# A two-layer expert kernel on one core: first layer reordered by readiness, zero fill moved to ScalarE, the shared expert given PSUM banks of its own

## The chip, the cores and the metric

The kernel runs on one core of a Trainium2 chip. The metric is the device time of one execution in microseconds (us). Each version is executed several times and the median counts; beside that stands one profiled execution, whose trace is what this document reads.

## What is computed

```python
x = x + first_layer(layernorm(x), token_ids, ctx)      # x: 1024 tokens of 256 numbers, float32
x = x + second_layer(layernorm(x), router_w, e_bias, w_up, w_down, shared_up, shared_down)

def first_layer(h, token_ids, W):                      # 4 experts of 256 x 256
    e = min(clip(token_ids, 0, 12499) // 3125, 3)      # the expert is fixed by the token's id
    return (silu(h @ W[e].T) * (h @ W[e].T)) @ W[e].T

def second_layer(h, ...):                              # 16 experts, 2 chosen for each token
    s = sigmoid(h @ router_w.T);  t = s + e_bias       # groups of 4 experts: the 2 best groups stay
    i = the two best experts of t in the groups that stay;  w = s[i] / sum(s[i])
    routed = sum over i of w * relu(h @ w_up[i])**2 @ w_down[i]
    return routed + relu(h @ shared_up)**2 @ shared_down
```

## The kernel before

The tokens are handled in 8 tiles of 128 rows. Every engine has its own hand-written list of instructions, and semaphores order them against the other engines; an engine runs its list strictly in order, so an instruction that waits holds up everything written behind it on that engine.

First layer. DVE and PE sort the tokens by expert with small 0/1 products (`place_tokens`, `invert_tokens`). GpSimd (POOL) then gathers the 8 tiles of X from HBM in that order (L332). Sorted, a tile holds one expert or a few neighbouring ones, and 11 pairs of a tile and an expert cover them all; which expert a pair has is loaded into engine registers at run time (`pair_experts`, L229). For each pair PE runs `hidden` (L447), ACT a sigmoid and a square, DVE their product (`gate`, L835), PE `project` (L458), and DVE adds the result to X under a mask (`add_tokens`, L844). The norm ahead of it is made in four groups of tiles, 0, 1 to 2, 3 to 5 and 6 to 7: DVE takes the statistics (`norm_stats`), works out the reciprocal root in a chain of small instructions (`norm_start`, `norm_guess`, `norm_end`, `norm_shift`), and DVE or ACT applies it (`apply_norm`); PE transposes the normed tile (`transpose_x1`). The weights W1 of a pair are copied inside SBUF by DMA from the SP queue, six pairs ahead.

Between the layers. When a tile of X is final, POOL takes its mean off (L342), PE transposes it (`transpose_x2`) and multiplies it with the router (`route`); SP writes it to a table in HBM. From the logits DVE picks groups and experts (`choose_groups`, `choose_experts`), PE counts ranks (`rank_rows`), DVE turns the ranks into places (`place_rows`), and PE inverts them (`invert_rows`). Then POOL gathers 16 tiles of rows XS (L354). PE fills the time of the choice with the shared expert: eight blocks of `shared_up_block` (L479), two per 128 of its width and half of the tokens, and `shared_down_tile` (L490), one per tile.

Second layer. 31 pairs of a row tile and an expert: `slot_up` (L527), ACT relu, DVE square (`slot_act`), `slot_down` (L535), DVE adds under a mask into Y (`add_rows`, L943). POOL scatters each finished tile of Y to HBM (L368). When all have landed they are read back, DVE weighs and adds them to X and also adds the shared expert (`add_shared`, L850), and POOL scatters the 8 result tiles to the output (L373).

The PSUM banks are T0/T1 for transposes, H0/H1 for the up products, Y0/Y1 for the down products of both layers and the shared expert, M0 (`COUNT`) and M1 (`LOGIT`) for counting, logits and ranks. Y is set to zero by four POOL memsets after the first layer's norms.

Of the kernel before, what the change touches and what calls it, by code (L numbers as in the profile page):

```python
# [8 lines left out]
P = 128  # L9
# [18 lines left out]
SD_EARLY = 2  # L28


def build(nc, x, token_ids, ctx_w, router_w, e_bias, w_up, w_down, shared_up, shared_down, out):
    ctx = ExitStack()
    with ctx:
# [139 lines left out]
        W_BANKS = [H[0], H[1], YB[0], YB[1]]  # L173
        ROUTER = TB[1][:, 0:KB * E2]
# [17 lines left out]
        centred = sem("centred")  # L192
# [3 lines left out]
        y_ready, y_free = sem("y_ready"), sem("y_free")  # L196
        logits_ready, logits_scaled, scored = sem("logits_ready"), sem("logits_scaled"), sem("scored")
# [19 lines left out]
        Y_SHARED = NP1  # L217
        Y_SLOTS = NP1 + SD_EARLY

        def y_use(t):  # L220
            return Y_SHARED + t if t < SD_EARLY else Y_SLOTS + NP2 + t - SD_EARLY

# [17 lines left out]
        def _(sp):  # L240
# [7 lines left out]
            sp.dma_start(su[:], shared_up.rearrange("(k p) n -> p k n", p=P)).then_inc(su_in, 16)  # L248
            sp.dma_start(sd[:], shared_down.rearrange("(k p) n -> p k n", p=P)).then_inc(sd_in, 16)
# [4 lines left out]
            for n in range(NP1):  # L254
                if n == NW1:
                    e += pair_experts(mybir.EngineType.SP, e_reg1, NW1, NP1, NT - 1, E1 - 1)
                if n >= NW1:
                    sp.wait_ge(y_ready, n - NW1 + 1)
                sp.dma_start(W1[:, n % NW1, :], WT[:, bass.ds(e[n] * (KB * F1), KB * F1)]
                             ).then_inc(w1_in[n % NW1], 16)  # L260

            for t in range(NT):
                sp.wait_ge(centred, t + 1)
                sp.dma_start(table_t[:, t, :], XN[:, t, :]).then_inc(table_out, 16)
# [18 lines left out]
        def _(pool):  # L283
# [52 lines left out]
            pool.wait_ge(scaled1, len(LN1_GROUPS))  # L336
            for q in range(4):
                pool.memset(Y[:, q * NR * D // 4:(q + 1) * NR * D // 4], 0.0).then_inc(y_zero, 1)  # L338
            pool.wait_ge(xt_moved, NT)
            for t in range(NT):  # L340
# [37 lines left out]
        def _(pe):  # L378
# [23 lines left out]

            def transpose_router():
# [22 lines left out]
            def transpose_x2(t):  # L426
                pe.wait_ge(centred, t + 1)
# [44 lines left out]
            def shared_up_block(m):  # L472
                c, ib = divmod(m, SB)
                use = H_SHARED + m
# [3 lines left out]
                for kb in range(KB):  # L478
                    last = pe.matmul(H[use % 2][:], su[:, kb, ib * P:(ib + 1) * P],  # L479
                                     XT2[:, kb, c * CW:(c + 1) * CW], start=(kb == 0), stop=(kb == KB - 1))  # L480
                last.then_inc(h_ready, 1)

            def shared_down_tile(t):
                use = y_use(t)
# [3 lines left out]
                pe.wait_ge(y_free, use - 1)  # L488
                for ib in range(SB):
                    last = pe.matmul(YB[use % 2][:, 0:D], GS[:, c * SB + ib, j * P:(j + 1) * P], sd[:, ib, :],  # L490
                                     start=(ib == 0), stop=(ib == SB - 1))
                last.then_inc(y_ready, 1)
# [69 lines left out]
            project(4)  # L562
            for t in range(*LN1_GROUPS[3]):
                transpose_x1(t)
# [6 lines left out]
            project(NP1 - 1)  # L571
            for t in range(5, NT):
# [29 lines left out]
        def _(act):  # L602
# [4 lines left out]

            def apply_norm(group, t):
                act.wait_ge(scaled1, group + 1)
# [50 lines left out]
            nc.scalar.activation(RT[:], ROUTER.rearrange("p (k e) -> p k e", k=KB), ACT.Copy).then_inc(rw_saved, 1)  # L660
            save_xt1(0)
# [6 lines left out]
            for t in range(*LN1_GROUPS[2]):  # L668
                apply_norm(2, t)
            for t in range(*LN1_GROUPS[2]):  # L670
                save_xt1(t)
            gate(3)
            gate(4)
            for t in range(*LN1_GROUPS[3]):
                apply_norm(3, t)
            gate(5)
            for t in range(*LN1_GROUPS[3]):
                save_xt1(t)
# [16 lines left out]
        def _(dve):  # L695
# [91 lines left out]
            def norm_start(t0, t1):  # L787
# [3 lines left out]
                link(V.tensor_scalar(var[:, cs], mv[:, cs, 1], EPS, None, ALU.add))  # L791
# [55 lines left out]
            def add_shared(t):  # L847
                use = y_use(t)
                dve.wait_ge(y_ready, use + 1)
                V.scalar_tensor_tensor(out=X[:, t * D:(t + 1) * D], in0=YB[use % 2][:, 0:D],  # L850
                                       scalar=rstd_squared[:, t:t + 1], in1=X[:, t * D:(t + 1) * D],
                                       op0=ALU.mult, op1=ALU.add).then_inc(y_free, 1)
# [108 lines left out]
            norm_shift(*LN1_GROUPS[0])  # L961
# [13 lines left out]
            norm_means(*LN1_GROUPS[2])  # L975
# [91 lines left out]
```

## Time and profile before

| | |
|---|---|
| median of 3 runs | 142.54 us (141.48 to 142.66) |
| the profiled execution: its time / its span | 142.68 us / 140.4 us |
| busy share PE, DVE, POOL, ACT | 75%, 61%, 47%, 32% |
| mean granted clock of PE | 0.897 of 2.4 GHz |

The span runs from the first to the last instruction of the trace; 2.28 us of the profiled execution's time lie outside of it. PE is the matmul engine, PEld its weight loads, DVE VectorE, ACT ScalarE, POOL GpSimd, SP the engine that issues most DMAs; a q behind an engine's name is its sequencer, which handles registers and waits. The granted clock is 1.00 at 2.4 GHz and 0.50 at 1.2 GHz.

### The profile page before, as it was taken

How to read it: one execution, taken by the hardware profiler on the slowest of the kernel's cores; microseconds unless marked ns; L12 is line 12 of the kernel's file. 1: busy time of each engine (PE TensorE's matmuls, PEld its weight loads, DVE VectorE, ACT ScalarE, POOL GpSimd, SP SyncE). 2: the span in 40 equal slices, each digit the busy share in tenths (PEclk: the TensorE clock that was granted, in tenths of full speed). 3: DMA queues.
4: the chain of work that ended last, by engine and by line, in shares of the span. 5: the costliest groups of instructions: out<-in, count | busy, mean ns of one | idle time of the engine just before them, and what ended most of it. 6: DMA issues, size and time to landing. Idle time of an engine off the chain costs nothing.

```text
span 140.4 us, 2495 instructions
## 1 busy us (share of the span) xinstructions
PE 105.2 (75%) x579; PEld 81.4 (58%) x579; DVE 86.1 (61%) x299; ACT 44.9 (32%) x115; POOL 65.5 (47%) x91
## 2 busy tenths in 40 slices
PE   0560759595799979999988709999999999995000
PEld 0540538384699966445446508998888886884000
DVE  2656792745766586960988522676778784279700
ACT  4150152736253421357533301565523230000000
POOL 7257720004986450000017877877747751117850
PEclk9997557999999995599999995999999999999755
DMA  2879920312359998000003864667665631298330
GB/s 80 280 267 310 334 84 0 116 39 87 137 151 302 355 391 303 4 0 0 0 0 104 247 178 148 173 207 258 231 224 195 219 116 37 71 313 326 114 110 2
DMA packets 13901, 22.86 MB, mean 163 GB/s; under 512 B 2096, under 2 KB 8640, under 8 KB 13888
## 3 DMA queue, kind: packets, MB, share of 16 engines
q1 hardware_dynamic: 10528, 12.22, 25.3%
q0 software_dynamic: 3360, 10.49, 23.4%
q8 instruction: 5, 0.08, 0.3%
q14 instruction: 8, 0.07, 0.2%
HBM read 11.56 MB, written 4.19 MB: 112 GB/s over the span
## 4 chain that ended last, share of the span: by engine, by line
PE 54%; DVE 16%; DMA 9%; issue 8%; POOL 3%; DVEq 2%; ACT 2%; POOLq 1%; SPq 0%
PE Y L535 11%; PE H L527 10%; PE H L479 10%; PE Y L458 6%; PE H L447 6%; PE T L413 5%; DMA X<-in_x,token_of 3%; PE Y L490 3%; DMA ctx_raw<-in_ctx 3%; DVEq L229 2%; POOL out L373 2%; DMA XS<-routed 2%; PE M L468 2%; DMA routed<-Y,dest 2%; DVE at_lane L921 2%
## 5 line engine op out<-in xcount | busy, mean ns | idle before, releaser
L354 POOL DMA_INDIRECT XS<-table,source x16 | 16.1, 1007 | 25.3 <-DVE source L929 20.7
L535 PE MATMUL Y<-WD,AT 128*128 (+1 forms) x62 | 20.5, 413 | 3.8 <-DVE AT L936 3.6
L368 POOL DMA_INDIRECT routed<-Y,dest x16 | 15.8, 988 | 10.1 <-POOLq L364 4.0
L527 PE MATMUL H<-XST,W 128*128 (+1 forms) x124 | 19.9, 284 | 0.3 <-issue 0.3
L527 PEld LDWEIGHTS H<-XST,W 128*128 128x128 f32 x124 | 16.9, 195 | 3.0 <-issue 1.8
L943 DVE SCALAR_TENSOR_TENSOR Y<-Y,mask 128x256 f32 (+1 forms) x31 | 15.0, 484 | 5.7 <-PE Y L535 2.8
L479 PE MATMUL H<-XT,su 128*128 128x512 f32 x32 | 17.4, 699 | 0.0
L447 PE MATMUL H<-XT,W 128*128 (+1 forms) x88 | 14.1, 310 | 1.6 <-issue 1.6
L490 PE MATMUL Y<-sd,GS 128*128 128x256 f32 x64 | 14.7, 383 | 0.7 <-issue 0.6
L447 PEld LDWEIGHTS H<-XT,W 128*128 128x128 f32 x88 | 12.5, 216 | 3.0 <-issue 2.8
L490 PEld LDWEIGHTS Y<-sd,GS 128*128 128x128 f32 x64 | 11.9, 190 | 3.7 <-issue 2.3
L458 PE MATMUL Y<-W,G 128*128 128x256 f32 x44 | 11.8, 391 | 2.7 <-DVE G L835 2.7
L413 PE MATMUL T<-ident,XN 128*128 128x128 f32 x32 | 6.9, 312 | 8.3 <-DVE XN L818 6.5
L653 ACT ACTIVATE R<-H 128x128 f32<-128x128 f32 x31 | 8.6, 277 | 13.1 <-PE H L527 12.4
L535 PEld LDWEIGHTS Y<-WD,AT 128*128 128x128 f32 x62 | 9.8, 198 | 4.9 <-DVE AT L936 4.4
L373 POOL DMA_INDIRECT out<-X,token_of x8 | 8.1, 1008 | 8.1 <-DVE X L1040 6.6
L936 DVE TENSOR_TENSOR AT<-R 128x128 f32<-128x128 f32 x31 | 9.1, 295 | 4.4 <-ACT R L653 3.5
L479 PEld LDWEIGHTS H<-XT,su 128*128 128x128 f32 x32 | 7.0, 226 | 8.0 <-issue 8.0
L332 POOL DMA_INDIRECT X<-in_x,token_of x8 | 8.2, 1022 | 6.1 <-DVE token_of L748 4.0
L338 POOL MEMSET Y<- 128x1024 f32 x4 | 3.6, 948 | 14.9 <-DVE shift L814 14.9
L625 ACT ACTIVATE XST<-T 128x256 f32<-128x256 f32 x16 | 6.0, 383 | 13.7 <-PE T L413 13.0
L413 PEld LDWEIGHTS T<-ident,XN 128*128 128x128 f32 x32 | 4.2, 153 | 10.4 <-DVE XN L818 6.9
(154 smaller groups left out, 154.7 us busy)
## 6 DMA issues: line engine op xcount, KB each, us to landing
W<-WU SPq DMA_DIRECT2D x31, 128.0 KB
W<-WT SPq DMA_DIRECT2D x11, 256.0 KB, 2.6
WU<-in_L_ffn_w_up POOLq DMA_DIRECT2D x1, 2048.0 KB, 11.7
WD<-in_L_ffn_w_down POOLq DMA_DIRECT2D x1, 2048.0 KB, 14.6
XS<-routed SPq DMA_DIRECT2D x8, 256.0 KB, 4.1
ctx_raw<-in_ctx SPq DMA_DIRECT2D x2, 512.0 KB, 4.1
table<-XN SPq DMA_DIRECT2D x8, 128.0 KB, 7.3
su<-in_L_ffn_shared_up SPq DMA_DIRECT2D x1, 512.0 KB, 6.2
```

The lines of the kernel that those rows point to most:

```text
L354: pool.indirect_dma_start(XS[:, r, :], None, table, bass.IndirectOffsetOnAxis(ap=source[:, r:r + 1], axis=0), bounds_check=TOKENS - 1, oob ...
L368: pool.indirect_dma_start(routed, bass.IndirectOffsetOnAxis(ap=dest[:, r:r + 1], axis=0), Y[:, r * D:(r + 1) * D], None, bounds_check=ROWS ...
L373: pool.indirect_dma_start(out_rows, bass.IndirectOffsetOnAxis(ap=token_of[:, t:t + 1], axis=0), X[:, t * D:(t + 1) * D], None, bounds_chec ...
L413: last = pe.transpose(b[:, kb * P:(kb + 1) * P], rows[:, kb * P:(kb + 1) * P], ident[:])
L447: last = pe.matmul(H[n % 2][:, b * P:(b + 1) * P], W1[:, n % NW1, kb * F1 + b * P:kb * F1 + (b + 1) * P], XT[:, bass.ds(n * D - e * D + kb ...
L458: last = pe.matmul(YB[n % 2][:, 0:D], G[:, n % 2, b * P:(b + 1) * P], W1[:, n % NW1, b * F1:(b + 1) * F1], start=(b == 0), stop=(b == 1))
L479: last = pe.matmul(H[use % 2][:], su[:, kb, ib * P:(ib + 1) * P], XT2[:, kb, c * CW:(c + 1) * CW], start=(kb == 0), stop=(kb == KB - 1))
L490: last = pe.matmul(YB[use % 2][:, 0:D], GS[:, c * SB + ib, j * P:(j + 1) * P], sd[:, ib, :], start=(ib == 0), stop=(ib == SB - 1))
L527: last = pe.matmul(H[use % 2][:, 0:P], W2[:, n % NW2, kb * F2:(kb + 1) * F2], XST[:, bass.ds(n * D - e * D + kb * P, P)], start=(kb == 0), ...
L535: pe.matmul(YB[use % 2][:, 0:D], AT[:, n % 2, :], WD[:, bass.ds(e * D, D)], start=True, stop=True).then_inc(y_ready, 1)
L936: V.tensor_tensor(AT[:, n % 2, :], R[:, n % 2, :], R[:, n % 2, :], ALU.mult).then_inc(a_ready, 1)
L943: V.scalar_tensor_tensor(out=Y[:, at], in0=YB[use % 2][:, 0:D], scalar=mask2[:, n:n + 1], in1=Y[:, at], op0=ALU.mult, op1=ALU.add).then_in ...
```

## The change

On PE the place of each token is inverted after one weight transpose instead of two. After the router's transpose twelve products that nobody reads (`warm_up`) are added. In the first layer `project(0)` moves ahead of `hidden(1)`, and the transposes of tiles 3 to 7 are spread between the pairs. DVE takes over the application of the norm for tiles 3 and 6, drops the first group's unused shift, and takes the mean off the last tile in place of POOL. ACT writes the zeroes of Y, in four instructions, ahead of the first tile's work. SP issues the loads of the shared weights `su`, `sd` after the first six copies of W1.

Between the layers half of the first up block goes into the gap that the last tile leaves (`shared_up_begun`), and four blocks instead of five stand ahead of the ranks; the inversion stands behind the sixth block instead of the seventh. The shared expert's down products get the banks M0 and M1 and semaphores of their own. In the second layer PE loads all 31 pair registers in one batch, and the second shared down tile stands behind the first `slot_up`. DVE loads 6 pair registers ahead of the pairs and the other 25 in batches of 5 behind pairs 0, 5, 10, 15 and 20; the first two `add_shared`, `steps_of_tiles` and `weigh` go behind pairs 0, 1, 2 and 16.

```diff
+            def warm_up():
+                for i in range(WARM_UP):
+                    pe.matmul(COUNT[:], ones[:], at_lane1[:, 0:CT, :].rearrange("p j n -> p (j n)"),
+                              start=True, stop=True)
...
+            def shared_up_begun(m):
+                c, use = m // SB, H_SHARED + m
+                pe.wait_ge(su_in, 16)
+                pe.wait_ge(xt_saved, NT + CT * (c + 1))
+                pe.wait_ge(h_free, use - 1)
+                shared_up_part(m, 0)
...
             place_tokens()
             transpose_w(0)
-            transpose_w(1)
             invert_tokens()
-            transpose_w(2)
-            transpose_w(3)
+            for m in range(1, E1):
+                transpose_w(m)
             transpose_router()
+            warm_up()
...
             transpose_x1(2)
+            project(0)
             hidden(1, e[1])
-            project(0)
             hidden(2, e[2])
             project(1)
-            for t in range(*LN1_GROUPS[2]):
-                transpose_x1(t)
+            transpose_x1(3)
+            project(2)
+            transpose_x1(4)
             hidden(3, e[3])
-            project(2)
+            transpose_x1(5)
             hidden(4, e[4])
             project(3)
             hidden(5, e[5])
+            transpose_x1(6)
+            transpose_x1(7)
             project(4)
...
             project(NP1 - 1)
+            shared_up_begun(0)
...
-            for m in range(5):
+            shared_up_block(0, first=1)
+            for m in range(1, 4):
                 shared_up_block(m)
             rank_rows()
+            shared_up_block(4)
             shared_up_block(5)
+            invert_rows()
             shared_up_block(6)
-            invert_rows()
             shared_up_block(7)
             shared_down_tile(0)
...
-            e = pair_experts(mybir.EngineType.PE, e_reg2, 0, 12, NR - 1, E2 - 1)
-            shared_down_tile(1)
-            e += pair_experts(mybir.EngineType.PE, e_reg2, 12, NP2, NR - 1, E2 - 1)
+            e = pair_experts(mybir.EngineType.PE, e_reg2, 0, NP2, NR - 1, E2 - 1)
...
                     slot_up(n, e[n])
+                if n == 0:
+                    shared_down_tile(1)
...
-            for t in range(SD_EARLY):
-                add_shared(t)
-            weigh()
-            e = pair_experts(mybir.EngineType.DVE, e_reg2, 0, NP2, NR - 1, E2 - 1)
-            steps_of_tiles()
-            dve.wait_ge(y_zero, 4)
+            e = pair_experts(mybir.EngineType.DVE, e_reg2, 0, EARLY_PAIRS, NR - 1, E2 - 1)
+            dve.wait_ge(y_zero, ZERO_PARTS)
...
                 add_rows(n, e[n])
+                if n < SD_EARLY:
+                    add_shared(n)
+                if n == SD_EARLY:
+                    steps_of_tiles()
+                if n % 5 == 0 and len(e) < NP2:
+                    e += pair_experts(mybir.EngineType.DVE, e_reg2, len(e), min(len(e) + 5, NP2), NR - 1, E2 - 1)
+                if n == NR:
+                    weigh()
```

## Rows read from the trace of the kernel before

**Rows 1.** Windows by stage: length, busy PE, PEld, DVE, ACT, POOL, clock, DMA, GB/s.

```profile
14.45:37.47 23.02, 16.68 (x84) 13.18 (x85) 14.35 (x66) 9.95 (x26) 7.24 (x9) 0.82 0.30 105
37.47:50.29 12.82, 12.82 (x92) 11.91 (x93) 8.01 (x22) 5.21 (x15) 8.09 (x8) 1.00 0.86 276
50.29:54.49 4.20, 3.17 (x23) 2.88 (x22) 3.20 (x14) 1.15 (x3) 1.84 (x2) 0.86 1.04 393
54.49:66.05 11.56, 11.56 (x25) 4.88 (x25) 6.72 (x43) 5.22 (x9) 0.00 (x0) 0.75 0.09 31
71.91:84.33 12.42, 7.47 (x34) 5.06 (x34) 7.91 (x25) 2.76 (x7) 8.70 (x9) 0.99 0.51 150
84.33:99.50 15.17, 15.17 (x98) 13.46 (x99) 9.07 (x24) 7.67 (x24) 11.51 (x13) 0.90 0.65 198
99.50:118.05 18.55, 18.32 (x110) 14.57 (x109) 14.55 (x38) 5.35 (x19) 10.73 (x11) 1.00 0.52 180
118.05:140.40 22.35, 10.37 (x48) 8.51 (x46) 9.76 (x22) 0.00 (x0) 9.05 (x9) 0.81 0.43 147
```

**Rows 2.** The same view on the stretches at the lower clock, inside their edges.

```profile
12.50:22.50 10.00, 5.85 (x23) 4.76 (x24) 7.00 (x37) 2.41 (x6) 4.86 (x5) 0.50 0.60 205
...
53.50:60.00 6.50, 6.50 (x11) 3.33 (x12) 5.11 (x37) 1.54 (x3) 0.00 (x0) 0.50 0.32 116
...
84.50:87.25 2.75, 2.75 (x10) 2.38 (x11) 0.55 (x2) 0.66 (x2) 2.14 (x3) 0.50 0.54 177
```

**Rows 3.** Timeline of the front: start us, us, instruction, idle before it.

```profile
4.82 1.28 DVE L741 TENSOR_TENSOR at_lane<-lane,lo 128x512 bf16<-128x512 f32 x2
...
6.67 0.41 PE L390 MATMUL T<-what,at_lane 128*128 128x16 bf16 x8
...
15.52 0.43 DVE L779 BATCH_NORM_STATS2 stats<-X 128x6 f32<-128x256 f32 x1 [0.72 <-DMA X<-in_x,token_of]
...
18.47 0.41 DVE L818 TENSOR_SCALAR XN<-X,mv,rstd 128x256 f32<-128x256 f32 x1
```

**Rows 4.** The line of the X gathers: from issue to landing.

```profile
DMA to landing us min/median/max: 2.7/3.5/4.4
```

**Rows 5.** Chain that ended last, 14 to 40 us: start us, us, what.

```profile
20.50 2.07 PE H L447 x8
22.57 0.96 PE Y L458 x4
...
26.14 1.58 ACT XN L610 x3
...
37.47 1.15 PE H L447 x8
```

**Rows 6.** Chain that ended last, 48 to 84 us.

```profile
54.49 11.56 PE H L479 x20
...
66.83 0.43 DVE cand L907
...
80.17 2.91 DVEq L229
```

**Rows 7.** Timeline of DVE: the end of the choice.

```profile
61.33 0.42 DVE L890 TENSOR_TENSOR_SCAN chosen_to<-same_token,chosen 128x128 bf16<-128x128 f32 x1
```

**Rows 8.** Line of the register loads, by sequencer: ns min/median/max.

```profile
L229 SPq TENSOR_LOAD <-e_reg x5: 727/1825/2952, 8.5 to 91.2; - x5
L229 PEldq TENSOR_LOAD <-e_reg x3: 870/1509/2187, 8.5 to 76.1; - x3
L229 DVEq TENSOR_LOAD <-e_reg x2: 1537/2304/3070, 9.5 to 80.0; - x2
```

**Rows 9.** Windows: the stretch of weigh, columns as in the first group.

```profile
78.46:80.17 1.71, 1.41 (x11) 1.20 (x12) 1.54 (x7) 0.75 (x3) 1.31 (x2) 1.00 0.83 261
```

**Rows 10.** Timeline of POOL: the last gather of a row tile.

```profile
92.87 1.00 POOL L354 DMA_INDIRECT XS<-table,source  x1 [0.30 <-issue]
```

**Rows 11.** Costliest groups of the page: DVE's add of a pair.

```profile
L943 DVE SCALAR_TENSOR_TENSOR Y<-Y,mask 128x256 f32 (+1 forms) x31 | 15.0, 484 | 5.7 <-PE Y L535 2.8
```

More of the change, by code:

```diff
@@ L173, in build @@
         W_BANKS = [H[0], H[1], YB[0], YB[1]]
+        SHARED = [COUNT, LOGIT]
         ROUTER = TB[1][:, 0:KB * E2]
@@ L335, in _ @@
                     bounds_check=TOKENS - 1, oob_is_err=False).then_inc(x_in[t], 16)
[L336 to L338 removed]
             pool.wait_ge(xt_moved, NT)
[L340 removed]
+            for t in range(NT - 1):
                 pool.wait_ge(mean_ready, t + 1)
@@ L477, in shared_up_block @@
                 pe.wait_ge(h_free, use - 1)
-                for kb in range(KB):
-                    last = pe.matmul(H[use % 2][:], su[:, kb, ib * P:(ib + 1) * P],
-                                     XT2[:, kb, c * CW:(c + 1) * CW], start=(kb == 0), stop=(kb == KB - 1))
+                shared_up_part(m, 0)
+            def shared_up_block(m, first=0):
+                c, use = m // SB, H_SHARED + m
+                pe.wait_ge(su_in, 16)
+                pe.wait_ge(xt_saved, NT + CT * (c + 1))
+                pe.wait_ge(h_free, use - 1)
+                for kb in range(first, KB):
+                    last = shared_up_part(m, kb)
                 last.then_inc(h_ready, 1)
             def shared_down_tile(t):
-                use = y_use(t)
                 c, j = divmod(t, CT)
@@ L606, in save_w, with zero_rows @@
                                      ).then_inc(w_saved, 1)
+            def zero_rows(part):
+                w = NR * D // ZERO_PARTS
+                nc.scalar.activation(Y[:, part * w:(part + 1) * w], thresholds[:, 0:1].broadcast_to([P, w]), ACT.Copy,
+                                     scale=0.0).then_inc(y_zero, 1)
             def apply_norm(group, t):
-                act.wait_ge(scaled1, group + 1)
+                act.wait_ge(scaled1, group)
                 nc.scalar.activation(XN[:, t, :], X[:, t * D:(t + 1) * D], ACT.Identity, bias=shift[:, t:t + 1],
@@ L660, in _ @@
             nc.scalar.activation(RT[:], ROUTER.rearrange("p (k e) -> p k e", k=KB), ACT.Copy).then_inc(rw_saved, 1)
+            for part in range(ZERO_PARTS):
+                zero_rows(part)
             save_xt1(0)
@@ L667, in _ @@
             gate(2)
[L668 to L671, printed above, removed]
+            apply_norm(2, 4)
+            save_xt1(3)
+            apply_norm(2, 5)
+            save_xt1(4)
             gate(3)
+            save_xt1(5)
             gate(4)
-            for t in range(*LN1_GROUPS[3]):
-                apply_norm(3, t)
+            apply_norm(3, 7)
             gate(5)
-            for t in range(*LN1_GROUPS[3]):
-                save_xt1(t)
+            save_xt1(6)
+            save_xt1(7)
             for n in range(6, NP1):
@@ L790, in norm_start @@
                 then(V.tensor_scalar(minus_half_var[:, cs], mv[:, cs, 1], EPS, -0.5, ALU.add, ALU.mult))
-                link(V.tensor_scalar(var[:, cs], mv[:, cs, 1], EPS, None, ALU.add))
+                then(V.tensor_scalar(var[:, cs], mv[:, cs, 1], EPS, None, ALU.add))
+                if centred_here is not None:
+                    t = centred_here
+                    V.tensor_scalar(XN[:, t, :], X[:, t * D:(t + 1) * D], mv[:, t, 0:1], None, ALU.subtract
+                                    ).then_inc(last_centred, 1)
+                settle()
                 link(V.tensor_scalar(guess[:, cs], var[:, cs].bitcast(I32), 1, None, ALU.arith_shift_right))
@@ L981, in _ @@
             norm_shift(*LN1_GROUPS[2])
+            apply_norm(3)
+            gate(2)
             add_tokens(1, e[1])
-            gate(2)
             for t in range(*LN1_GROUPS[3]):
```

67 lines of the change are left out of this document (38 added, 29 removed).

## The prediction

> **What bounds the kernel now.** I read the windows by stage first, then the chain that ended last, then the timeline where the chain changes engine. The windows [rows 1] cut the span into stages of different limits. From 37.47 to 50.29 us PE is busy for all of the 12.82 us at the full clock: there only less PE work would help, and the change leaves that work as it is. The same holds from 84.33 to 99.50. But PE is idle for 6.3 of the 23.02 us ahead of 37.47, for 5.0 of the 12.42 us from 71.91 to 84.33, and it runs at 1.2 GHz from about 12.4 to 22.6, from 53.4 to 60.1 and from 84.2 to 87.5 [rows 2]. These three places are what the change touches; each clock loss lies in or behind a stretch in which PE did little.
>
> The chain says what PE waits for. In the front a norm group waits for the pair ahead of it: `hidden(1)` runs from 20.50 to 22.57, `project(0)` only behind it, and the three norms of the next group start at 26.14 [rows 5]. Between the layers the choice of experts is done at 61.33 + 0.42 = 61.75 [rows 7], but the ranks wait behind five up blocks, 54.49 to 66.05, and DVE goes on with `cand` at 66.83 [rows 6]. Ahead of the row pairs DVE loads 31 registers in 2.91 us with nothing beside it [rows 6]. The last 22.35 us [rows 1] start with the last scatter of Y; no step of them gets shorter, and I cost the tail at nothing, with 0.2 either way. Its cover is that six shared tiles, 10.37 us of PE, fit into it; the new banks keep two of them in flight as before.
>
> **Part 1, the first layer (until the last project, 50.29).** (a) The inversion of places runs at 6.67, behind two weight transposes, though the lanes are there at 4.82 + 1.28 = 6.10 [rows 3]. Behind one transpose it starts at about 6.15: 0.5 us off every gather. The fourth weight transpose, and so the first W1 copy, come about 0.5 later. I cost that at nothing, as the first `hidden` stands well behind it; without that cover it is +0.5. (b) The statistics of tile 2 wait for its gather until 15.52 [rows 3]; gathers land 2.7 to 4.4 us after their issue [rows 4], and `su` and `sd` no longer share the DMA engines then. At the median of 3.5 it would gain 0.9, but the statistics of tile 1 (0.43) stand right ahead: I take 0.4 (0 to 0.7). The norm of tile 1, ended at 18.47 + 0.41 = 18.88 [rows 3], is then there at 18.0. (c) `project(0)` now follows the two transposes, at about 18.8. At 1.2 GHz it takes some 1.75 (0.96 was mostly at the full clock [rows 5]), so `hidden(1)` ends at 20.55 + 2.07 = 22.6, as before, but the add of pair 0 and the root chain of tiles 3 to 5 are then no longer behind it. Before, project's end at 23.53 was followed by 2.61 us of chain until 26.14 [rows 5]; now only `gate(1)` with its two activations (an estimate of 1.1) and five of the eleven small steps (1.0) are left: 24.7, and DVE norms tile 3 itself in 0.41: 25.1. ACT had it at 26.14 + 1.58/3 = 26.7, so 1.6 is gained. (d) From there to `hidden(6)` at 37.47 [rows 5] the kernel before took 10.7. The new DVE list has 22 instructions until tile 6 is normed, at the mean of 14.35/66 = 0.217 us [rows 1] 4.8; ACT's norm of tile 7 (0.53), one gate (0.42), `project(4)` (0.9) and the copy (0.4) add 2.3: 7.1. PE's own work there (five transposes, three hidden, three project, an estimate of 6.7) just fits. So `hidden(6)` starts at 25.1 + 7.1 = 32.2, **5.3 us earlier**.
>
> Costs hidden here: the zeroes by ACT (four of 1024 columns; an estimate of 1.05 each from ACT's 0.6 for 512, 4.2 in sum, against 3.6 on POOL) end at about 14.5, when the first tile's copy is due; at 1.3 each the copy is 1.0 late, which the norm of tile 1 at 18.0 still covers. The twelve unread products lie in PE's idle time ahead of 14.45. I do not count on them to hold the clock: PE has one tile's work until 18 and falls to 1.2 GHz with or without them. If they hold it, `project(0)` and `hidden(1)` give back 1.9. Ends for this part: -7.2 with that clock, -1.7 if only (c) comes.
>
> **Part 2, from the last project to the inverted rows (50.29 to 71.91).** DVE takes the last tile's mean off in 0.41 instead of POOL, inside the root chain, so that the choice moves by little; I take 0.2 earlier, 61.55 for `chosen_to`. The five blocks are 20 instructions in 11.56 us, 5.6 of them at half clock: 8.75 at the full clock, 1.75 a block. Half a block (0.9) now goes into the gap, where PE is busy for 3.17 of 4.20 us at a mean clock of 0.86 [rows 1]. Denser work there should keep the clock. Then 3.5 blocks, 6.1 us from about 53.7, end at 59.8, ahead of the choice. From the blocks' end to `cand` it took 0.78 (66.05 to 66.83 [rows 6]); from 61.55 that gives 62.3: **4.5 us earlier**. Blocks 4 and 5 (3.5 us) end at about 66.2, ahead of the lanes (DVE's chain, unchanged, ends 4.8 behind `cand`), so the inversion ends at 67.4 instead of 71.91. Ends: -4.9 (choice 0.6 earlier), and -1.7: PE is now idle for about 1.2 ahead of the ranks, whose products are small; if the clock falls there, blocks 4 and 5 take 7.0, end at 69.7 and the inversion at 70.2.
>
> **Part 3, the row pairs (71.91 to 118.05, 46.14 us).** PE has one block more behind the inversion (1.75), one shared tile less (10.37/6 = 1.73 [rows 1]). Its registers come in one batch; the two of before ended at 76.1 + 2.19 = 78.3 [rows 8], 6.4 behind the inversion, and started with the pair list, which has not moved against it. Joined they end no later: I take 6.4, and 7.2 if the loads start only behind the last queued product. Two transposes, the copy and `slot_up(0)` then take about 1.6, the second shared tile 1.75, a transpose and `slot_up(1)` 0.7: the first `slot_down` at 10.4 behind the inversion, where it was at 12.42. DVE's 31 loads, the shared adds, `weigh` and the steps no longer hold it: it loads six registers behind the masks and is early. That is 2.0; and with PE idle for less than a microsecond at a time the clock should not fall, which gives back half of 3.2: 1.6.
>
> Against it stands what DVE now does between pairs. Up to the last transpose PE takes 1.1 per pair and DVE 0.77 (14.55/19 [rows 1]): two adds of 0.48, the steps (under 1.25, what lies between 83.08 and 84.33) and three batches of loads fit mostly into DVE's 6.1 idle us of the stretch; I take 0.6 for the steps. A batch of five: the two rows of DVE, 11 registers in 1.54 and 31 in 3.07 [rows 8], give 0.70 + 0.077 each, 1.08; it can run beside the add of 0.48 [rows 11], so 0.6 net. SP's shortest row is 0.73, which would be 0.25. Behind the last transpose PE takes about 0.95 per pair, and DVE has 4.0 us idle in 18.55. There `weigh` (1.71 [rows 9]) and two batches come, 2.9 in all; the banks let PE run ahead by about half a microsecond, so I take 1.8. Sum: -2.0 - 1.6 + 0.6 + 1.8 = **1.2 earlier**. Ends: -3.6 if all of it hides (more is shut out: the last gather is issued 20.96 behind the inversion [rows 10] and lands some 3 later, near 24, where PE wants that tile at about 24.6), +3.0 if all 6.6 is on the path.
>
> The Trainium skill, page "DMA: Bandwidth & Descriptors", section "Latency and other measured facts", gives a register load a floor of about 600 ns, which the compiler spreads by unrolling; it speaks against six batches in place of one. The constant of 0.70 above agrees with it. Were the floor a batch's whole cost, a batch would be 0.1 net and part 3 would give 2.2 instead of 1.2.
>
> **The rivals.** *The clock still falls between the layers.* For it: it fell there, and the new wait ahead of the ranks adds a thin stretch. In the old place it costs 1.4 (3.25 us of work by 60.1, the blocks end at 63.0), ahead of the ranks 2.8: 133 to 134.5 us, say 133.5. *DVE becomes the bound of the row pairs.* It has 31 times 0.77 and 6.6 more, 30.5, against PE's 34 of before; it decides where the extras bunch, at pairs 15 to 20. Price 4.2 over my value: 135.9. *The first layer does not get ahead*: each norm group still meets a late product, and only the 1.6 of (c) stays: 135.4. Against it: the DVE list has no wait on PE left that is not long done, by my times. *Slower than before:* PE stays at 1.2 GHz through the dense stretch of the first layer, 12.82 us becoming 25.6. Against it: the dense work brought the clock back at 22.6, at 60.1 and at 87.5. It decides from about 25 us more at the low clock (11.0 + 1.4 = 12.4 lost at half a microsecond each); with the whole stretch low 131.7 + 12.8 = 144.5.
>
> **How the numbers follow.** -5.3 - 4.5 - 1.2 = -11.0 on the profiled execution's 142.68 us gives **131.7 us**; that execution lies 0.14 above the median of 142.54. Chances: this forecast 0.52, clock between the layers 0.22, first layer 0.12, DVE bound 0.11, slower 0.03. The own ends of the forecast reach to about 128.3 (unread products that hold the clock, most of the loop hidden). The range, 128.3 to 136.3 us, takes in three rivals. A measurement of this kernel tells about 1% from no change. Faster by more 0.94, within 0.03, slower 0.03.
>
> **What would show it.** `hidden(6)` near 32, last project near 45, `cand` 12 us behind it instead of 16.5, the inversion 5 behind that, the first `slot_down` 10.4 behind the inversion with the clock at 1.00, pairs 15 to 21 stretched by some 2 us behind `weigh`, and 22.35 us from the last add to the end. The forecast fails if PE shows new idle time in front of the gates of pairs 1 to 4, if the clock is at 0.50 behind the last project, or if DVE shows no idle time over the row pairs.

## The result, and the profile after

The changed kernel takes 135.67 us (median of 4 runs) against 142.25 of the kernel before (141.48 to 142.66, 4 runs); the ratio is 0.9508, 95% interval 0.9411 to 0.9606. One of the four runs, at 158.25 us with a mean clock of 0.668, is left out of the ratio. The profiled execution took 135.93 us, with a span of 134.1 and a mean clock of 0.947; before, 142.68, 140.4 and 0.897. It is faster, by 6.75 us on the profiled executions where 11.0 were forecast.

First the windows by stage of the changed kernel (columns as in [rows 1]): from the first transpose of the first layer to `hidden(6)`, to the last project, to the end of the gap, to the choice, to the inverted rows, to the first `slot_down`, to the last transpose of a row tile, to the last add of a pair, and the tail.

```profile
13.87:31.68 17.81, 14.79 (x84) 12.33 (x85) 14.17 (x64) 8.98 (x24) 3.21 (x4) 0.90 0.61 214
31.68:44.74 13.06, 12.92 (x92) 11.75 (x91) 9.14 (x25) 5.21 (x15) 8.62 (x8) 1.00 0.80 258
44.74:48.28 3.54, 3.42 (x26) 2.70 (x25) 3.01 (x15) 1.15 (x3) 0.93 (x1) 1.00 1.04 394
48.28:55.13 6.85, 6.09 (x15) 2.40 (x14) 6.00 (x42) 4.68 (x9) 0.00 (x0) 1.00 0.32 114
55.13:61.34 6.21, 5.53 (x49) 3.23 (x50) 5.33 (x12) 2.99 (x5) 0.00 (x0) 1.00 0.00 0
61.34:71.98 10.64, 9.03 (x38) 5.86 (x38) 4.65 (x13) 3.75 (x8) 7.24 (x8) 1.00 0.49 148
71.98:87.62 15.64, 14.49 (x101) 12.62 (x99) 10.42 (x29) 8.32 (x26) 8.89 (x9) 1.00 0.67 189
87.62:111.55 23.93, 19.99 (x111) 16.42 (x110) 15.46 (x43) 5.14 (x19) 14.93 (x15) 0.93 0.44 154
111.55:134.10 22.55, 10.08 (x46) 8.24 (x44) 9.86 (x23) 0.00 (x0) 9.02 (x9) 0.84 0.43 146
```

`hidden(6)` comes at 31.68 where it came at 37.47, the last project ends at 44.74 where it ended at 50.29, and the rows are inverted at 61.34 where it was 71.91 [rows 1]: 10.6 us are won there. From 44.74 to 71.98 the granted clock is 1.00, in the place where it stood at 0.50 for 6.5 us [rows 2]. Then 4.1 are given back: the row pairs, from the inversion to the last add, take 50.2 us instead of 46.1. Of that the stretch behind the last transpose alone takes 23.93 us. In the kernel before the last transpose starts at 99.71, so the 18.55 of [rows 1] hold 0.21 us ahead of it, and the like stretch is 18.34:

```profile
99.71 0.38 PE L413 MATMUL T<-ident,XS 128*128 128x128 f32 x2
```

The PE work is about the same, 19.99 us busy against 18.11, with the half clock in the difference of 1.9 (the mean is 0.93). PE is idle for 3.9 us there, before for 0.2. The tail of 22.55 is as it was (22.35).

The chain that ended last, of the changed kernel, names what PE waited for in that stretch:

```profile
90.40 0.61 PE Y L557 x2
...
91.28 0.48 DVE Y L980
91.77 1.36 DVEq L229
...
93.25 0.06 DVE AT L973
...
94.09 0.34 DVE pv L934
...
95.40 0.30 DVE AT L973
...
95.82 1.03 PE Y L557 x2
96.85 0.85 PE H L549 x4
97.70 0.85 PE Y L557 x2
98.56 0.85 PE H L549 x4
99.41 0.53 PE Y L557 x2
...
100.71 1.44 DVEq L229
...
102.69 0.69 PE Y L557 x2
```

Read from the top: an add of a pair ends, the batch of five register loads behind pair 15 goes on for 1.36 us beyond it, and only then DVE squares the next `AT`, for which PE waits. One pair later `weigh` (94.01 to 95.48) does the same. PE's products behind it take 0.85 to 1.03 where they take 0.43 to 0.71 elsewhere in the chain: the clock fell to 0.50 in this stretch, in which PE, by its timeline, had stood idle for 1.33 and 1.01 us:

```profile
93.67 0.69 PE L557 MATMUL Y<-WD,AT 128*128 x2 [1.33 <-DVE AT L973]
...
95.82 1.03 PE L557 MATMUL Y<-WD,AT 128*128 x2 [1.01 <-DVE AT L973]
```

Behind pair 20 the next batch costs 1.44 more. These are pairs 15 to 20, the place that the prediction gave for its second rival.

The timeline of the changed kernel's front (start us, us, instruction) answers to [rows 3, 5]:

```profile
6.53 0.17 DVE L781 TENSOR_REDUCE token_of<-T 128x8 int32<-128x16 f32 x1 [0.37 <-PE T L390]
...
13.73 0.95 DVE L812 BATCH_NORM_STATS2 stats<-X 128x6 f32<-128x256 f32 x2
...
17.29 0.41 DVE L856 TENSOR_SCALAR XN<-X,mv,rstd 128x256 f32<-128x256 f32 x1
...
18.67 1.91 PE L466 MATMUL Y<-W,G 128*128 128x256 f32 x4
...
23.71 0.41 DVE L856 TENSOR_SCALAR XN<-X,mv,rstd 128x256 f32<-128x256 f32 x1
...
31.68 1.05 PE L455 MATMUL H<-XT,W 128*128 x8
```

The places are inverted 0.6 earlier (`token_of` was at 7.12), the statistics of tile 2 no longer wait, `project(0)` comes at 18.67, and tile 3 is normed at 24.12 where ACT began its group at 26.14.

### The profile page after: what moved, and what is told of

It reads as the page before. It is cut to its first block, busy times and chain, and to the rows that moved or that the text cites. A ratio compares the mean times of both kernels' runs of the same rounds, so it can differ in the third digit from the quotient of the medians.

```text
span 134.1 us, 2523 instructions
## 1 busy us (share of the span) xinstructions
PE 104.3 (78%) x591; PEld 80.8 (60%) x591; DVE 85.9 (64%) x301; ACT 48.0 (36%) x117; POOL 61.2 (46%) x86
## 4 chain that ended last, share of the span: by engine, by line
PE 37%; DVE 24%; DMA 11%; issue 9%; POOL 7%; DVEq 4%; ACT 2%; SPq 1%; POOLq 1%
PE Y L557 10%; PE H L549 8%; PE Y L466 5%; PE T L418 4%; PE H L455 4%; DMA XS<-routed 3%; DVEq L229 3%; DMA W<-WU 3%; DMA X<-in_x,token_of 3%; PE M L476 2%; DVE Y L980 2%; DMA routed<-Y,dest 2%; DVE at_lane L958 2%; DVE X L1080 2%; POOL XN L342 1%
## 5 line engine op out<-in xcount | busy, mean ns | idle before, releaser
L549 PEld LDWEIGHTS H<-XST,W 128*128 128x128 f32 x124 | 17.7, 200 | 2.8 <-issue 0.8
L342 POOL TENSOR_SCALAR XN<-X,mv 128x256 f32<-128x256 f32 x7 | 6.6, 948 | 18.1 <-DVE mv L861 18.1
L512 PE MATMUL M<-sd,GS 128*128 128x256 f32 x64 | 14.5, 380 | 0.3 <-DVE X L887 0.3
L482 PE MATMUL H<-XT,su 128*128 128x512 f32 x32 | 14.6, 600 | 0.0
L512 PEld LDWEIGHTS M<-sd,GS 128*128 128x128 f32 x64 | 12.0, 190 | 2.7 <-issue 1.2
L466 PE MATMUL Y<-W,G 128*128 128x256 f32 x44 | 12.7, 414 | 0.6 <-DVE G L873 0.6
L455 PE MATMUL H<-XT,W 128*128 (+1 forms) x88 | 12.1, 284 | 0.5 <-issue 0.5
L455 PEld LDWEIGHTS H<-XT,W 128*128 128x128 f32 x88 | 11.3, 197 | 1.1 <-issue 0.7
L482 PEld LDWEIGHTS H<-XT,su 128*128 128x128 f32 x32 | 5.8, 190 | 5.8 <-issue 5.7
L466 PEld LDWEIGHTS Y<-W,G 128*128 128x128 f32 x44 | 8.0, 203 | 2.1 <-DVE G L873 1.3
```

Of the source, the lines that this page charges most:

```text
L455: last = pe.matmul(H[n % 2][:, b * P:(b + 1) * P], W1[:, n % NW1, kb * F1 + b * P:kb * F1 + (b + 1) * P], XT[:, bass.ds(n * D - e * D + kb ...
L466: last = pe.matmul(YB[n % 2][:, 0:D], G[:, n % 2, b * P:(b + 1) * P], W1[:, n % NW1, b * F1:(b + 1) * F1], start=(b == 0), stop=(b == 1))
L482: return pe.matmul(H[(H_SHARED + m) % 2][:], su[:, kb, ib * P:(ib + 1) * P], XT2[:, kb, c * CW:(c + 1) * CW], start=(kb == 0), stop=(kb == ...
L512: last = pe.matmul(SHARED[t % 2][:, 0:D], GS[:, c * SB + ib, j * P:(j + 1) * P], sd[:, ib, :], start=(ib == 0), stop=(ib == SB - 1))
L549: last = pe.matmul(H[use % 2][:, 0:P], W2[:, n % NW2, kb * F2:(kb + 1) * F2], XST[:, bass.ds(n * D - e * D + kb * P, P)], start=(kb == 0), ...
```

## The experiments

Times are medians with their lowest and highest run. Three sets of kernels ran on three chips; the kernel before took 141.86, 141.06 and 142.26 us beside them. "Theory" below is that the register loads and `weigh`, put between the pairs, hold PE behind the last transpose, and that the clock falls in the thin stretch that they make; its rivals are that `weigh` alone does it, and those that each expectation names. The stages of the row pairs, each from one profile (the start of `dest`, the start of the last transpose, the end of the last add). The medians come from different chips; the changed kernel's own two lie 1.5 us apart.

| kernel | us | inversion to last add | inversion to last transpose | last transpose to last add | half clock behind the last transpose |
|---|---|---|---|---|---|
| before | 142.25 | 46.1 | 27.8 | 18.3 | no (ahead of it) |
| changed | 135.67 | 50.2 | 26.3 | 23.9 | yes |
| changed, again | 134.16 | 47.8 | 25.4 | 22.4 | no |
| 1, loads ahead | 132.21 | 46.0 | 26.2 | 19.8 | no |
| 2, weigh last | 134.05 | 47.1 | 25.9 | 21.2 | no |
| 3, both | 131.75 | 44.6 | 26.1 | 18.5 | no |
| 4, gap empty | 134.93 | 48.9 | 25.6 | 23.3 | yes |
| 6, both, weigh earlier | 130.51 | 45.0 | 26.5 | 18.5 | no |
| 6, again | 131.35 | 44.7 | 26.1 | 18.6 | no |
| 7, no unread products | 135.02 | 49.7 | 25.7 | 23.9 | yes |
| 8, old order | 138.98 | 49.8 | 25.9 | 23.8 | yes |
| 9, half copies | 130.43 | 43.9 | 25.3 | 18.6 | no |
| 10, as the sixth | 133.26 | 46.8 | 28.2 | 18.7 | only its first 0.2 us |
| 11, shared loads first | 132.73 | 45.0 | 26.4 | 18.5 | no (ahead of the pairs) |

**First: all 31 loads ahead of the pairs.**

```diff
-SD_EARLY, EARLY_PAIRS = 2, 6
+SD_EARLY, EARLY_PAIRS = 2, 31
```

> Edit: DVE loads all 31 pair registers in one batch ahead of the pairs; weigh stays behind pair 16. Theory A (each batch of loads between pairs holds back the square of the next pair, and PE with it): the batch of 31 takes about 3.1 us and fits into the 4.1 us in which DVE now waits for the first relu, so the waits of PE behind pairs 5, 15 and 20 (0.6, 1.3 and 1.4 us) go, and the time falls by 3 to 5 us, to 131 to 133; weigh's wait of 1.0 stays. Rival B (weigh, a chain of linked instructions, is what holds the pairs and lets the clock fall; the loads run beside the adds): below 1 us gained, 135 or more.

Measured: 132.21 us (130.37 to 134.0). One batch of 3.68 us now stands ahead of the first pair, where DVE had been idle for 4.1 us in the changed kernel, and the stretch behind the last transpose is 19.8 us long, 1.3 over the 18.5 of the third kernel, which has neither the loads nor `weigh` between the pairs: what `weigh` is still worth.

**Second: `weigh` behind the pairs and the shared adds, the batches stay.**

```diff
-                if n == NR:
-                    weigh()
...
                 add_shared(t)
+            weigh()
             settle()
```

> Edit: weigh goes behind the pairs and the adds of shared tiles 2 to 4, where DVE waits for the rows read back; the batches of loads stay. Theory A: only weigh's own wait of 1.0 us goes, and up to 1.7 more if the clock then does not fall behind pair 17: 133 to 135 us; the waits of 1.3 and 1.4 behind pairs 15 and 20 stay in the trace. Rival B: the whole loss behind pair 14, some 5 us, goes: 130.5 to 131.5.

Measured: 134.05 us (133.24 to 134.56), ratio to the kernel before 0.9480 (0.9384 to 0.9575). Behind the last transpose 21.2 us remain, 2.7 over the third kernel: the two batches, of 1.97 and 1.83 us. `weigh` alone is not the cause.

**Third: both edits.**

> Edit: both of the former, all loads ahead of the pairs and weigh behind them. Theory A: the pairs behind the last transpose take 18.5 to 19 us, as in the kernel before, instead of 23.9, the clock stays at 1.00 over the pairs, and the time is about 130, 129.5 to 131. Rival C (something else makes the pairs slow, such as the landing of gathers or weights, or a clock that falls by itself): less than 3 us gained in sum, 133 or more, with PE waiting for a DMA or the clock at 0.50 in the same place.

Measured: 131.75 us (131.15 to 132.41), ratio 0.9316 (0.9224 to 0.9408). The row pairs take 44.6 us, 1.5 less than in the kernel before, where part 3 had forecast 1.2 less; and 18.5 of them lie behind the last transpose, where the kernel before has 18.3:

```profile
87.85:106.39 18.54, 18.27 (x111) 14.72 (x110) 14.29 (x37) 5.14 (x19) 13.95 (x15) 1.00 0.55 191
```

The stretch and the clock came as theory A has them, the time did not: the median lies 0.75 above the 131 that it allows. What is late now is the gathers, and, in the tail, `weigh` itself: it ends at 113.0, so the first add of a row that was read back comes 6.6 us behind the last add of a pair, against 6.0 in the changed kernel.

**Fourth: nothing in the gap of the last tile.** The half block moves back behind the routes, so that four whole blocks stand ahead of the ranks.

```diff
             project(NP1 - 1)
-            shared_up_begun(0)
...
-            shared_up_block(0, first=1)
-            for m in range(1, 4):
+            for m in range(4):
```

> Edit: the half block in the last tile's gap is taken out, and the first up block runs whole behind the routes, four blocks ahead of the ranks as before. Theory A (the gap's products keep the clock): the clock falls to 0.50 behind the last project as it did in the kernel before, the four blocks end 2 to 3.5 us later, and the ranks with them: 137.5 to 139 us. Rival D (the clock stays without them): the blocks end 0.9 later, of which 0.76 is covered by the wait for the choice: no more than 0.3 us, about 136.

Measured: 134.93 us (134.15 to 135.96), ratio 0.9533 (0.9427 to 0.9638). Windows of this kernel around the blocks:

```profile
44.00:48.00 4.00, 3.45 (x26) 2.96 (x25) 3.44 (x18) 1.15 (x3) 0.92 (x1) 0.99 1.04 392
48.00:51.40 3.40, 3.40 (x5) 1.35 (x4) 2.82 (x13) 0.59 (x2) 0.00 (x0) 0.51 0.67 242
51.40:56.00 4.60, 4.60 (x12) 2.00 (x11) 3.80 (x31) 3.39 (x6) 0.00 (x0) 1.00 0.00 0
```

Without the half block the clock falls right behind the start of the blocks (47.62) and is back 3.4 us later; the four blocks last until the ranks start at 56.27, and `cand` stands 12.75 behind the last project instead of 11.5. In the other twelve profiles of kernels with the half block no fall is recorded there. So the half block in the gap keeps the clock, and is worth 1.25 us of that stage. The mechanism is theory A's, its price was not: 137.5 to 139 us were expected. The total does not resolve the gain, as it lies between the changed kernel's own two medians, 134.16 and 135.67.

**Fifth: the changed kernel again**, beside the next three.

> The changed kernel itself, beside the three that follow. 135.5 us, as before; it is the mark from which they are counted, and a second profile of it shows whether the PE waits of 1.33, 1.01 and 1.36 us behind pairs 15, 16 and 20 and the half clock behind them come back at the same places.

Measured: 134.16 us (133.69 to 134.27), ratio 0.9531 (0.9471 to 0.9592). The granted clock in 40 slices of the span, first the changed kernel's first profile, then this one:

```profile
PEclk9999968999999999999999999999869999999955
PEclk9999967999999999999999999999999999999755
```

PE waits 1.32 and 1.01 us at the same two places, yet this time the clock does not fall behind them, and the products there keep their 0.69 us:

```profile
92.75 0.69 PE L557 MATMUL Y<-WD,AT 128*128 x2 [1.32 <-DVE AT L973]
...
94.89 0.69 PE L557 MATMUL Y<-WD,AT 128*128 x2 [1.01 <-DVE AT L973]
```

```profile
86.69:109.06 22.37, 18.57 (x111) 14.97 (x110) 15.45 (x43) 5.14 (x19) 14.52 (x15) 1.00 0.47 164
```

The stretch behind the last transpose is 22.4 us long, so the batches and `weigh` by themselves cost 3.8 against the third kernel's 18.5, and the fall of the first profile 1.6 more.

**Sixth: as the third, with `weigh` directly behind the last pair.**

```diff
+            weigh()
             for t in range(SD_EARLY, 5):
                 add_shared(t)
             settle()
```

> All 31 loads ahead of the pairs, weigh directly behind the last add of the pairs and ahead of the shared adds 2 to 4. Theory A (what DVE does between pairs holds PE): row pairs 44.6 us from the inversion to the last add as with both, and the first read-back add 5.96 behind the last add again, not 6.61, so 0.65 less than with weigh behind the shared adds: 131.1 us. Rival: weigh's 1.7 us push the shared adds, these hold the banks of PE's last shared tiles, and the tail is longer by up to 1.7: 133.4 us.

Measured: 130.51 us (129.91 to 130.86), ratio 0.9271 (0.9196 to 0.9345), which is 0.973 of the changed kernel on the same chip. It is the lowest median of the kernels that leave nothing out, but its ratio does not set it apart from the third's (0.9316, 0.9224 to 0.9408). The first add of a read-back row stands 5.9 behind the last pair. Its windows, from the first `slot_down` to the last transpose and from there to the last add:

```profile
71.19:87.53 16.34, 14.37 (x100) 12.38 (x99) 10.52 (x29) 8.29 (x26) 10.24 (x12) 1.00 0.66 189
87.53:106.07 18.54, 18.17 (x111) 14.68 (x110) 14.27 (x38) 5.14 (x19) 13.95 (x14) 1.00 0.56 193
```

PE is busy for 18.17 of the last 18.54 us. Ahead of the last transpose it is idle for 2.0, and the waits of the row pairs say for what (a transpose's weight load, PEld, and its product, PE, wait at the same time, so the two do not add up):

```profile
PEld T L418 <- DMA XS<-table,source: 2.5, 2, 2.1
PE T L418 <- DMA XS<-table,source: 1.9, 2, 1.7
```

**Seventh: no unread products** (`WARM_UP = 0`).

> The changed kernel without its twelve unread products. The prediction costed them at nothing, since PE would fall to the low clock with or without them: then the time stays within 0.5 us of the changed kernel and the clock is low in the same stretch, some 17 to 21 us. Rival: they are what held the clock until 17.2 (before it fell at 12.4); then it falls near 12.5, the first transposes, hidden(0) and project(0) run at half speed for longer, and hidden(6) comes 0.5 to 2 us later, 136 to 137.5 us.

Measured: 135.02 us (134.01 to 137.57), ratio 0.9535 (0.9448 to 0.9623); 0.9 above the fifth run's 134.16; `hidden(6)` at 31.60 us, with the products 31.57. Its PE timeline:

```profile
14.97 2.05 PE L455 MATMUL H<-XT,W 128*128 128x128 f32 x8 [0.52 <-issue]
...
18.73 1.91 PE L466 MATMUL Y<-W,G 128*128 128x256 f32 x4
```

The first layer's time stays, as costed; the median is 0.9 higher, where the expectation allowed 0.5, and this profile has the fall of the clock between the pairs that the fifth has not. The mechanism is half of each theory: without the products `hidden(0)` runs at half speed (2.05 us against 1.13), with them it does not, and PE then waits 1.64 us for the next norm instead of 0.51. `project(0)` takes 1.91 either way. They hold the clock for work that has time to spare.

**Eighth: the first layer's order of before.**

```diff
-            project(0)
             hidden(1, e[1])
+            project(0)
             hidden(2, e[2])
             project(1)
-            transpose_x1(3)
+            for t in range(*LN1_GROUPS[2]):
+                transpose_x1(t)
...
-            add_tokens(0, e[0])
             norm_start(*LN1_GROUPS[2])
+            add_tokens(0, e[0])
...
-            apply_norm(3)
```

The rest of PE's, ACT's and DVE's lists goes back likewise, as far as pair 6.

> The changed kernel with the first layer's order of before on PE, ACT and DVE (hidden(1) ahead of project(0), transposes in groups of three, norms 3 and 6 back on ACT); the early inversion, the moved loads of the shared weights, the unread products and the zeroes on ACT stay. If the order is what gained, as steps (c) and (d) have it, hidden(6) goes from 31.7 to between 36 and 37 and the time rises by 4.5 to 5.3, to about 140.5 us. Rival: the gain came from the earlier inversion, the clock held longer and the earlier gather; then hidden(6) comes by 34 and the time rises by under 2.5.

Measured: 138.98 us (138.58 to 140.09), ratio 0.9862 (0.9793 to 0.993). In its PE timeline `hidden(6)` reads:

```profile
36.51 1.15 PE L455 MATMUL H<-XT,W 128*128 x8 [0.59 <-issue]
```

That is 4.9 us behind the changed kernel's 31.57 on the same chip, and the total is 4.8 behind: the order is worth nearly all of part 1 by itself.

**Ninth: half of each W2 copy**, like the next two an edit of the sixth kernel. It leaves out half of the up weights, so its time alone is of use.

```diff
-                sp.dma_start(W2[:, n % NW2, :], WU[:, bass.ds(e[n] * (KB * F2), KB * F2)]
+                sp.dma_start(W2[:, n % NW2, 0:F2], WU[:, bass.ds(e[n] * (KB * F2), F2)]
```

> The sixth kernel, with only the first half of each of the 31 copies of WU into W2 (64 KB in place of 128 KB, so half of the up weights that slot_up reads are not those of the pair; its time alone is of use). In the sixth kernel PE waits 4.4 us for gathers of XS in front of four transposes; they take 2.5 to 5.2 us from issue to landing. If the copies share the DMA engines with them and hold them, the landing falls to about 3 us, as I took it for the last gather, the last transpose comes 1 to 1.5 us sooner behind the inversion (26.5 there, 24.3 in the prediction), and the time falls by about 1 us. Rival: the gathers are issued 1.32 us apart by POOL and land late for their own reasons; then the landing stays near 3.7 us in the median and the time stays within 0.3 us.

Measured: 130.43 us (129.94 to 131.19), ratio 0.9184 (0.9105 to 0.9264). The landing of the XS tile's transfers (gathers and reads back), here and in the sixth kernel again:

```profile
DMA to landing us min/median/max: 2.7/3.5/5.1
DMA to landing us min/median/max: 2.7/3.6/5.3
```

PE's waits for gathers go from 1.3 to 0.4 us (those of its weight loads, at the same time, from 2.0 to 1.2; the 4.4 of the expectation adds up both) and the last transpose comes 0.7 sooner, but the landing moves by 0.1 to 0.2 only, and the total by less than a measurement tells. Halving the copies takes a little of the gathers' delay away; whether their number, or something else, makes up the rest is not shown.

**Tenth: what a register load costs.** Three calls of this function, with 1, 5 and 10, at two places of DVE's list:

```diff
+            def price(n):
+                pair_experts(mybir.EngineType.DVE, e_reg1, 0, n, NT - 1, E1 - 1)
```

> The sixth kernel with loads of 1, 5 and 10 registers that nobody uses, on DVE, at two places: behind the norm roots of tiles 1 and 2 (17 us, DMA engines at a share of 0.85 to 1.0) and ahead of the wait for the ranks (55 us, DMA share 0). If the price of a load goes with what the DMA engines carry, five registers cost about 0.65 us in the quiet place and 1.2 to 1.9 in the dense one. Rival: the price is fixed by the count, 0.70 and 0.077 a register as the prediction had it; then 1.08 for five in both places, 0.78 for one, 1.47 for ten.

Nothing was measured of it: the trace has the two rows of DVE loads that the sixth kernel has, and 2,518 instructions as there, so loads that nobody reads leave no instruction. It is one more profile of the sixth kernel's instructions, 133.26 us in the one run, and shows something else. Windows:

```profile
82.00:84.00 2.00, 2.00 (x15) 1.56 (x13) 1.31 (x5) 1.32 (x4) 1.41 (x2) 1.00 0.91 233
84.00:86.00 2.00, 0.17 (x2) 0.10 (x2) 0.76 (x2) 0.00 (x0) 0.00 (x0) 1.00 0.75 217
86.00:88.00 2.00, 2.00 (x9) 1.52 (x10) 0.29 (x1) 0.66 (x2) 0.79 (x1) 0.68 0.11 37
88.00:90.00 2.00, 2.00 (x10) 1.71 (x9) 0.78 (x2) 0.66 (x2) 1.39 (x3) 0.50 0.39 135
```

One gather landed late, PE did 0.17 us of work in two, and the clock then stood at 0.50 until 90. The faster version is not safe from the fall either.

**Eleventh: the loads of `su` and `sd` at the head of SP's list.**

```diff
+            sp.dma_start(su[:], shared_up.rearrange("(k p) n -> p k n", p=P)).then_inc(su_in, 16)
+            sp.dma_start(sd[:], shared_down.rearrange("(k p) n -> p k n", p=P)).then_inc(sd_in, 16)
             sp.wait_ge(pairs1_ready, 1)
...
                 if n == NW1:
-                    sp.dma_start(su[:], ...)
-                    sp.dma_start(sd[:], ...)
```

> The sixth kernel with the loads of su and sd back at the head of SP's list, as in the kernel before. Step (b) took them out of the way of the gathers of X: if that is what brought the statistics of tile 2 forward (13.73 us, before 15.52), they come at 15 or later again, the norm of tile 1 with them, and hidden(6) 0.4 to 1.5 us later. Rival: tile 2 came early through the earlier inversion alone; then hidden(6) moves by less than 0.2.

Measured: 132.73 us (130.76 to 134.04), ratio 0.9232 (0.9141 to 0.9323). In its timeline, the statistics of tiles 0, and 1 and 2:

```profile
12.66 0.43 DVE L813 BATCH_NORM_STATS2 stats<-X 128x6 f32<-128x256 f32 x1 [3.96 <-DMA X<-in_x,token_of]
...
15.69 0.74 DVE L813 BATCH_NORM_STATS2 stats<-X 128x6 f32<-128x256 f32 x2
```

In the sixth kernel beside it they start at 10.79 and 13.79. The gather of tile 0 takes 5.0 us to land instead of 3.0, 1.9 later; the statistics of tiles 1 and 2 follow without a wait in DVE's list, and `hidden(6)` comes at 33.95 against 31.97. These rows are from the longest of its five executions, 134.04 us. The medians differ by 1.4 us, but the runs of each kernel spread over 2.5 to 3.3, so the total does not resolve it.

**Twelfth: the sixth kernel again.**

> The sixth kernel again, unchanged, as the mark for the three ahead of it on their chip: 130.5 us; 45.0 us from the inversion to the last add of the pairs, and no half clock there.

Measured: 131.35 us (129.53 to 132.01); 44.7 us from the inversion to the last add, no half clock between the pairs.

## Why the prediction was right in two parts and wrong in the third

**Part 1** held: forecast 5.3, measured 5.55 at the end of the last project. (c) `project(0)` at 18.8 came at 18.67, and tile 3's norm, forecast to end at 25.1, ended at 24.12, since the clock was back sooner: `hidden(1)` and `hidden(2)` together took 2.22 us from 20.38, where I had 2.07 for the first alone. (d) From there to `hidden(6)` 7.1 were forecast and 7.56 passed. The eighth run shows that the order does it. (b) had its reason wrong. In the kernel before, `sd` was issued at 3.73 and landed 7.1 us later, at about 10.8, and the gather of tile 2 was issued at 11.06, so it met neither load. The size was near all the same: (a) and (b) were to bring the norm of tile 1 0.9 earlier, and it came 1.2 earlier (17.70 against 18.88). In the eleventh run the loads meet the gather of tile 0, which (a) issues earlier; there `hidden(6)` comes 2.0 later without the move. As that gather took 3.0 us in the kernel before, with the loads ahead of it too, and that run has one profile, what the move is worth by itself stays open. The forecast needed little of it, as (c) and (d) took the first layer's pace from DVE's list. The unread products were worth nothing, as costed, though not for the reason given. The zeroes took 3.89 us on ACT and ended at 13.64, ahead of the first tile's copy at 14.35.

**Part 2** held: forecast 4.5, measured 5.0. The blocks end ahead of the choice, PE waits 0.76 for it without losing the clock, and `cand` is 11.5 behind the last project (forecast 12). The first rival, the clock falling here, did not happen; the fourth run shows that it does when the gap is left empty, for 3.4 us, and that it then costs 1.25 (the rival had 1.4).

**Part 3** failed: forecast 1.2 earlier, measured 4.1 later, outside the ends of -3.6 and +3.0. Its start was right, with the first `slot_down` 10.6 behind the inversion (forecast 10.4) at the full clock. Three things were not:

The term of 1.8 for `weigh` and two batches behind the last transpose is the one that failed. I sized a batch of five at 0.70 + 0.077 each, 1.08 in all and 0.6 beside an add; behind pairs 15 and 20 it took 1.82 and 1.90, and 1.36 and 1.44 net of the add. With `weigh`, 1.5, that is 4.3 us between the pairs where I had 2.9, and PE's lead hid some 0.5 of it where I had 1.1. The term measured 3.8 (fifth run against third), and the third run, which takes all of it away, has 18.5 us where the kernel before had 18.3. The estimate was a line through two batches of 11 and 31 registers [rows 8]; the same five registers cost 0.64 to 1.90 by where they stand.

To that the clock added 1.6 in the first profile, behind PE waits that the prediction had put below a microsecond each. The runs do not settle when the thin stretch tips it: with the batches and `weigh` in place it fell in four of five profiles (the changed kernel, the fourth, seventh and eighth), with waits as long in the fifth.

Ahead of the last transpose only 1.5 of some 3.0 came. The first `slot_down` was 1.8 earlier (forecast 2.0), but from there to the last transpose 15.64 us passed, where 15.38 had passed with 3.1 of them at half clock. PE stood idle for 1.14 there, mostly behind what DVE does after pairs 0 and 5, where I had 0.6 for the steps and nothing for the batches. The eleventh run, in which PE waits 0.2, takes 14.14 us for that stretch at the full clock, so the half clock had cost nearer 1.2 (an estimate from these two stretches) than 1.6. In the changed kernel the chain passes through the batches, but from the inversion on the stretch is no shorter without them (26.1 and 26.5 us in the third and sixth runs), since then PE waits for gathers. The last is issued 20.94 behind the inversion, as before [rows 10], and lands 4.3 later, where I had some 3; PE transposes it 1.1 behind that. Why the gathers land so late is open: halving the copies beside them moved the transpose by 0.7.

So the time came out at the second rival's 135.9, and where the rival had placed it, but not by its mechanism. DVE is busy for 15.5 of the 23.9 us behind the last transpose, 18.3 with the loads net of the adds; it isn't short of time, but PE runs so little ahead of it that nearly all of what DVE does between the pairs is PE's wait as well. That the time lies inside the range is owed to the range, which took in this rival's price; the forecast itself missed by 4.2 us. Part 3 missed by 5.3, of which parts 1 and 2 won back 0.75. That the rival's number was met is luck, with 1.6 us from a clock fall that it did not have.

In sum, on the profiled executions: -5.55 - 5.0 + 4.1, +0.2 in the tail and -0.45 outside the span give -6.7 of the measured -6.75.

## What to carry to other kernels

In a loop where one engine hands over to another each round, an addition between rounds is hidden only up to the lead that the buffers give (here some 0.5 us); put it where the loop waits for something else (all loads ahead of the first pair cost nothing, `weigh` behind the last one neither), or pay it whole. Price a register load by a row at the place where it will stand, not by a line through batches elsewhere. And look at the clock behind the waits that a change adds on PE (here 1.0 to 1.4 us long): what they cost may come only in some executions.

## What the runs showed of the hardware that was not expected

**A batch of five register loads cost 0.60 to 1.97 us, by its place.** In the fifth run, two batches on DVE's queue (count, ns min/median/max) and the windows in which they ran (columns as in [rows 1]):

```profile
L229 DVEq TENSOR_LOAD <-e_reg x1: 628/628/628, 85.0 to 85.0; - x1
L229 DVEq TENSOR_LOAD <-e_reg x1: 1809/1809/1809, 90.4 to 90.4; - x1
```

```profile
85.00:85.63 0.63, 0.63 (x6) 0.53 (x6) 0.43 (x1) 0.57 (x2) 0.00 (x0) 1.00 0.63 221
90.40:92.20 1.80, 1.03 (x8) 0.75 (x6) 0.45 (x1) 0.55 (x2) 1.50 (x2) 1.00 0.65 227
```

The DMA engines are as busy in the one as in the other (0.63 and 0.65), so their share alone doesn't set the price. What differs is POOL: it issues nothing in the first window and scatters for 1.50 of the 1.80 us of the second. In all six profiles with such batches (changed, second, fourth, fifth, seventh and eighth run) the batch behind pair 10 falls between the last gather and the first scatter and costs 0.60 to 0.64; the twenty-four others of five registers, with POOL issuing indirect transfers beside them, cost 1.19 to 1.97. That is a coincidence of place in six traces, at the same place each time, not a cause shown; the tenth run, which was to test the price, gave nothing. The floor of about 600 ns for a register load that the Trainium skill gives (page "DMA: Bandwidth & Descriptors", section "Latency and other measured facts") agrees with the cheap batches; a batch was up to 3.3 times that.

**The clock row can miss a fall.** In the seventh run every window of the front shows a clock of 1.00, while `hidden(0)` takes 2.05 us and `project(0)` 1.91, as at half clock in the other runs. The clock row of its page, in 40 slices of the span:

```profile
PEclk9999999999999999999999999999869999999955
```

Durations of one and the same product were the surer sign here.
